# Expert pages at fixed places, fp16 page products in pairs, a plain store

**Trace summary.** The page is one execution under the profiler, slowest core; times in us unless marked ns, Lnnn a source line. Parts: engine busy times, 40 slices in busy tenths (PEclk is TensorE's granted clock), DMA queues, the critical chain, the costliest instruction groups (busy, mean ns, idle before and its releaser), DMA issues. The chain is left out here.

```text
span 515.0 us, 8292 instructions
## 1 busy us (share of the span) xinstructions
PE 407.3 (79%) x2461; PEld 257.1 (50%) x2461; DVE 295.3 (57%) x755; ACT 226.1 (44%) x441; POOL 133.1 (26%) x135
## 2 busy tenths in 40 slices
PE   0027959999999999994999994687612999999990
PEld 0005646666666666652555553444211666666650
DVE  4899896675766757502687766698550223333320
ACT  0148756566666666601765632855300222222220
POOL 6640330000000000004100001036570465555561
PEclk9999989999999999998999997788755555555555
DMA  7840000000000000003999930225222466666542
GB/s 228 232 4 0 1 1 1 2 1 0 1 0 1 0 1 1 0 1 90 215 227 274 104 82 16 90 72 155 77 92 87 67 97 95 110 92 112 87 48 30
DMA packets 50994, 36.00 MB, mean 70 GB/s; under 512 B 21222, under 2 KB 48497, under 8 KB 50958
## 3 DMA queue, kind: packets, MB, share of 16 engines
q1 hardware_dynamic: 43166, 25.41, 22.6%
q0 software_dynamic: 7792, 10.14, 12.3%
HBM read 15.47 MB, written 20.07 MB: 69 GB/s over the span
## 5 line engine op out<-in xcount | busy, mean ns | idle before, releaser
L263 PE MATMUL h_ps<-at,xhl 128*128 (+1 forms) x800 | 149.7, 337 | 0.1
L302 ACT ACTIVATE at<-build_ps 128x500 f32 (+1 forms) x160 | 103.9, 730 | 63.0 <-PE build_ps L256 62.7
L263 PEld LDWEIGHTS h_ps<-at,xhl 128*128 (+1 forms) x800 | 76.0, 99 | 49.4 <-issue 3.1
L226 DVE TENSOR_TENSOR zoh<-iota,z 128x1008 f16<-128x1008 f16 x80 | 56.6, 708 | 45.0 <-PE build_ps L256 44.7
L1553 POOL DMA_INDIRECT out_dram<-og,ids x40 | 62.8, 1571 | 48.3 <-DVE ids L1672 48.0
L256 PE MATMUL build_ps<-zoh,soh 128*128 128x126 f16 x640 | 54.2, 232 | 12.6 <-DVE soh L226 11.3
L1671 DVE TENSOR_SCALAR og<-d_ps 128x256 f32<-128x256 f32 x40 | 17.0, 425 | 74.3 <-PE d_ps L1601 74.3
L256 PEld LDWEIGHTS build_ps<-zoh,soh 128*128 128x128 f16 x640 | 45.6, 104 | 25.1 <-DVE soh L226 11.1
L226 DVE TENSOR_TENSOR soh<-iota,slo 128x1024 f16<-128x1024 f16 x80 | 57.1, 714 | 0.0
L1601 PE MATMUL d_ps<-wc,hg 65*128 65x256 f32 x80 | 48.5, 713 | 0.0
L1630 ACT ACTIVATE xgT<-t_ps 128x256 f32<-128x256 f32 x40 | 15.3, 384 | 71.6 <-PE t_ps L1583 71.6
(11 more groups left out here) (192 smaller groups left out, 445.5 us busy)
## 6 DMA issues: line engine op xcount, KB each, us to landing
by_expert<-zeros SPq DMA_DIRECT2D x1, 7168.0 KB, 42.1
xg<-by_expert SPq DMA_DIRECT2D x20, 257.0 KB, 2.8
xt<-in_x_dram SPq DMA_DIRECT2D x4, 640.0 KB, 5.3
out_dram<-xt SPq DMA_DIRECT2D x4, 640.0 KB
ew<-in_L_ffn_W_dram SPq DMA_DIRECT2D x1, 2048.0 KB, 21.0
w<-in_L_gnn_W_dram SPq DMA_DIRECT2D x2, 512.0 KB, 7.5
out_dram<-zeros SPq DMA_DIRECT2D x1, 1024.0 KB, 21.1
out_dram<-og,ids POOLq DMA_INDIRECT x40, 3.9
```

What stands on the lines that cost most here:

```text
L226: dve.tensor_tensor(to[:, u].rearrange("p b (i two) -> p b i two", two=2), iota16[:, 0:n].rearrange("p (i two) -> p i two", two=2).unsquee ...
L263: last = pe_.matmul(self.h_ps[:, g % 2, k, 0:GN], xhl[:, bass.ds(t, 1), part, k * P:(k + 1) * P].rearrange("p a b -> p (a b)"), self.at[:, ...
L302: act_.activation(to.rearrange("p t (b r) -> p b t r", r=W), fr.rearrange("p b (t r) -> p b t r", r=W), ACT.Copy).then_inc(self.s_at, 1)
```

**Timings so far.**

- median of 3 runs: 516.83 us (515.83 to 518.37)
- span of the profiled execution: 515.0 us
- PE busy: 407.3 us (79%)
- DVE busy: 295.3 us (57%)
- ACT busy: 226.1 us (44%)
- POOL busy: 133.1 us (26%)

**Reference program.**

```python
x = x + _L0_gnn_ref(_layernorm(x), src, dst, ...)
# _L0_ffn_ref on xf = _layernorm(x):
logits = xf @ router_w.T + router_b
idx = jnp.argmax(logits, axis=-1)
w1t = jnp.take(W1, idx, axis=0)            # 256 x 64 for each token
h = jnp.einsum('nd,ndh->nh', xf, w1t) + jnp.take(b1, idx, axis=0)
h = jax.nn.relu(h)
w2t = jnp.take(W2, idx, axis=0)            # 64 x 256
out = jnp.einsum('nh,nhd->nd', h, w2t) + jnp.take(b2, idx, axis=0)
x = x + jax.nn.relu(out)
```

**Patch.** Every expert has one page at a fixed place, and four slots, chosen at run time, take the second page of experts with more than 128 tokens; a slow general path (left out below) serves any other case. The scattered row is now the raw residual sum with the token's two normalising numbers and its own number; normalising is repeated on the loaded page, and the residual is added there, so the page is stored without accumulation and the output is not written ahead. The page products become three fp16 products each, in 18 pairs of pages. The expert weights are split into high and low halves during the two-layer network, in six chunks of 2048 columns, and their bounds are summed. The pages that no token fills are preset during the edge sums instead of during the two-layer network. Loops of the network over groups are unrolled. The pages run in the router's block, without a block boundary between.

```diff
-    by_expert = nc.dram_tensor("by_expert", [CHUNKS * P, DW], F32, kind="Internal").ap()
+    by_expert = nc.dram_tensor("by_expert", [NE * STRIDE * P, XW], F32, kind="Internal").ap()
...
# edge sums, SP
+                for page in range(2):
+                    sp.dma_start(page_of.rearrange("p (e c) d -> p e c d", c=STRIDE)[:, :, page, :],
+                                 nobody[:].unsqueeze(1).broadcast_to([P, NE, XW])).then_inc(s_pages, 16)
...
# two-layer network, SP (before: one load of all expert weights, fill of all pages)
-                sp.dma_start(pages_of[:, :, 0:D], zeros[:].unsqueeze(1).broadcast_to([P, CHUNKS, D]))\
-                  .then_inc(s_zeroed, 16)
+                for c in range(ECH):
+                    n, raw = raw_of(c)
+                    if c >= 3:
+                        sp.wait_ge(s_elo, c - 2)
+                        sp.wait_ge(s_esq, c - 2)
...
# two-layer network, ScalarE
+                def expert_high(c):
+                    n, raw = raw_of(c)
+                    act.wait_ge(s_raw[c], 16 if c < C1S else 32)
+                    act.wait_ge(s_ezero, 5)
+                    act_.activation(halves_of(c)[0], shaped(c, raw), ACT.Square,
+                                    accum_out=esq[0:n, c:c + 1]).then_inc(s_esq, 1)
+                    act.wait_ge(s_esq, c + 1)
+                    act_.activation(halves_of(c)[0], shaped(c, raw), ACT.Copy,
+                                    scale=W1S if c < C1S else W2S).then_inc(s_ehi, 1)
...
+                for g in range(GROUPS):
+                    relu(g, g % 2, g >= 2)
+                    if g + 2 < GROUPS:
+                        high(g + 2, g % 2, True)
+                    if 1 <= g <= ECH:
+                        expert_high(g - 1)
+                    if g == ECH:
+                        expert_bias()
...
# router, GpSimd
-                            xs[0:n, t, :], None).then_inc(s_disp, 16)
+                            xt[0:n, t, :], None).then_inc(s_disp, 16)
...
+                for j in range(NPR):
+                    i = j % RING
+                    pool.wait_ge(s_og, j + 1)
+                    for q in range(PAIR):
+                        pool_.indirect_dma_start(
+                            out, bass.IndirectOffsetOnAxis(ap=xg[:, i, q, ID:XW].bitcast(I32), axis=0),
+                            og[:, i, q, :], None, bounds_check=N - 1, oob_is_err=False).then_inc(s_st[i], 16)
...
# pages, TensorE
+                def turn(j):
+                    pe.wait_ge(s_pn, PAIR * (j + 1))
+                    if j >= 2:
+                        pe.wait_ge(s_xl, j - 1)
+                    for k in range(KD):
+                        for q in range(PAIR):
+                            last = pe_.transpose(...)
...
+                    for q in range(PAIR):
+                        we, _, be, e = weights_of(j * PAIR + q)
+                        to = u_ps[:, j % 2, q * P:(q + 1) * P]
+                        pe_.matmul(to, be[:, e:e + 2, :].rearrange("p e h -> p (e h)"), one_row[:], start=True,
+                                   stop=False, skip_group_check=True)
+                        for k in range(KD):
+                            for part, x_ in ((0, xh), (0, xl), (1, xh)):
+                                last = pe_.matmul(to, we[:, part, k, e:e + 2, :].rearrange("p e h -> p (e h)"),
+                                                  x_[:, j % 2, k, q, :], start=False,
+                                                  stop=(k == KD - 1 and part == 1), skip_group_check=True)
...
+                        for n, (h_, part) in enumerate(((hh, 0), (hh, 1), (hl, 0))):
+                            last = pe_.matmul(d_ps[:, (j % 2) * PAIR + q, 0:D], h_[:, j % 2, q * P:(q + 1) * P],
+                                              we[:, part, e, :], start=(n == 0), stop=(n == 2))
...
# pages, ScalarE
+                for j in range(NPR + 3):
+                    if j < NPR:
+                        normalise_page(j)
+                    if 1 <= j <= NPR:
+                        high_page(j - 1)
+                    if 2 <= j <= NPR + 1:
+                        relu_page(j - 2)
+                    if 3 <= j:
+                        out_page(j - 3)
...
# pages, VectorE
+                extra_slots()
+                for j in range(NPR + 2):
+                    if j < NPR:
+                        low_page(j)
+                    if 1 <= j <= NPR:
+                        hid_page(j - 1)
+                    if 2 <= j:
+                        out_page(j - 2)
```

More of the change, by code:

```diff
@@ L33 @@
 GN = STEPS * BPS * W
-SLOTS = 8
-SPARE_ROWS = SLOTS * P
+SPARE_ROWS = 8 * P
+XS2 = 2048.0
+W1S = 4096.0
+B1S = 256.0
+HS2 = 16.0
+W2S = 256.0
+W1_SQUARES = 225.0
+W2_SQUARES = 62500.0
+EXTRA = 4
+PAIR = 2
+RING = 4
 def ceil_div(a, b):
@@ new lines, in gnn_moe_kernel @@
+            low_row = sb("low_row", [2, 2], F32, ctx)
+            s_raw = [sem(f"expert_raw{c}", ctx) for c in range(ECH)]
+            s_eb = sem("expert_bias_in", ctx)
+            s_ezero = sem("expert_padding_zeroed", ctx)
+            s_ehi = sem("expert_high_ready", ctx)
+            s_elo = sem("expert_low_ready", ctx)
+            s_esq = sem("expert_squares_summed", ctx)
+            s_ebx = sem("expert_bias_scaled", ctx)
+            block = ctx.enter_context(nc.Block())
+            EPC1 = ECW // (KD * EH)
@@ new lines, in gnn_moe_kernel, with raw_of, halves_of @@
+            EPC2 = ECW // D
+            C1S = NE // EPC1
+            def raw_of(c):
+                base = (c % 3) * ECW
+                if c < C1S:
+                    return P, xflat[:, base:base + ECW]
+                return EH + 1, xflat[0:EH + 1, base:base + ECW]
+            def halves_of(c):
+                if c < C1S:
+                    es = slice(c * EPC1, (c + 1) * EPC1)
+                    return [e1[:, part, :, es, :].rearrange("p k e h -> p e k h") for part in range(2)]
+                es = slice((c - C1S) * EPC2, (c - C1S + 1) * EPC2)
+                return [e2[:, part, es, :] for part in range(2)]
@@ L770, in gnn_moe_kernel @@
+                sp.wait_ge(s_elo, 4)
+                sp.wait_ge(s_esq, 4)
+                sp.dma_start(ebraw, eb1.rearrange("(a e) h -> a (e h)", a=1).broadcast_to([2, NE * EH]))\
+                  .then_inc(s_eb, 16)
+                for c in range(ECH):
+                    sp.wait_ge(s_raw[c], 16 if c < C1S else 32)
+                sp.wait_ge(s_eb, 16)
             PRODUCTS = ((0, 0), (0, 1), (1, 0))
@@ L799, in _ @@
                 up(0, 0, False)
[L800 to L810, removed]
+                for g in range(1, GROUPS):
+                    up(g, g % 2, True)
+                    down(g - 1, (g - 1) % 2, g >= 2)
                 pe.wait_ge(s_broken, 1)
                 pe_.matmul(up_ps[0:1, 0, 0:1], brokenp[:], ones32[:], start=True, stop=True).then_inc(s_over, 1)
-                down(GROUPS - 1, 1, True)
+                down(GROUPS - 1, (GROUPS - 1) % 2, True)
             @block.scalar
             def _(act):
+                def expert_high(c):
[7 more added lines that the diff above has]
+                                    scale=W1S if c < C1S else W2S).then_inc(s_ehi, 1)
                 def high(g, u, wait):
@@ L908, in check_bounds, with expert_low, expert_bias_rows @@
                     dve.tensor_reduce(brokenp[:], broken[:], AX.X, ALU.add).then_inc(s_broken, 1)
+                def expert_low(c):
+                    n, raw = raw_of(c)
+                    hi, lo = halves_of(c)
+                    vec.wait_ge(s_ehi, c + 1)
+                    if c < C1S:
+                        for k in range(KD):
+                            last = dve.scalar_tensor_tensor(out=lo[:, :, k], in0=shaped(c, raw)[:, :, k], scalar=W1S,
+                                                            in1=hi[:, :, k], op0=ALU.mult, op1=ALU.subtract)
+                    else:
+                        last = dve.scalar_tensor_tensor(out=lo, in0=shaped(c, raw), scalar=W2S, in1=hi, op0=ALU.mult,
+                                                        op1=ALU.subtract)
+                    last.then_inc(s_elo, 1)
+                def expert_bias_rows():
+                    vec.wait_ge(s_ezero, 5)
+                    vec.wait_ge(s_ebx, 2)
+                    dve.scalar_tensor_tensor(out=b1rows, in0=b1rows,
+                                             scalar=low_row[:, 1:2], in1=ebraw, op0=ALU.mult, op1=ALU.add)
                 low(0, 0)
                 low(1, 1)
[L912 to L926, removed]
+                for g in range(GROUPS):
+                    low_hid(g, g % 2)
+                    if 1 <= g < GROUPS - 1:
+                        keep(g - 1, (g - 1) % 2, GN)
+                    if g + 2 < GROUPS:
+                        low(g + 2, g % 2)
+                    if 1 <= g <= ECH:
+                        expert_low(g - 1)
+                expert_bias_rows()
                 check_bounds()
@@ L1053, in gnn_moe_kernel @@
```

(227 more changed lines are left out.)

593 lines of the change are left out of this document (276 added, 317 removed).

**Forecast.** TensorE at half clock was taken to bound the kernel from about 396 us to the end. Sum: 516.8 - 34 (pages) + 12 (network) - 5 (ahead of the pages) = 490 us, range 473 to 507.

**After the run.** Slower: a run takes 14.6% more time than it did.

The kernel with the change took 592.2 us (median of 4 runs, 590.47 to 594.0) against 517.12 us before (median of 4, 515.83 to 518.37): a ratio of 1.1456, 95% interval 1.1421 to 1.1492. It is slower by 14.6%, and the forecast was 490 us.

A forecast was written before the change was run, and what follows sets the result against it.

The forecast's parts named there:

- The page stage: From about 396 us to the end: 18 pairs replace 40 pages of 105 us and take about 71 us, 34 less.
- TensorE then needs 4.2 us a pair, some 4.5 with waits: 81 us: Page pairs at half clock: four fp32 transposes at 1.27 us each plus fp16 products of 2.9 us.
- the alternative of 3.2 to 3.7 us for the other engines: Page pairs at full clock: ScalarE, VectorE and GpSimd bind through two stores, 58 to 67 us in all.
- The price of TensorE's work: Page pairs: transposes and fp16 products priced by columns at half clock, 4.2 us a pair on TensorE.
- its clock: TensorE in the page pairs: the fp16 stream may bring the full clock, as in the network's stretch (0.93).
- The way to the other side: Half clock, five-engine loop of two buffers at 6 us a pair (108 us), network 18 us longer: about 533 us; slower 0.06.
- The network: Two-layer network: splitting expert weights adds two ScalarE passes (3.8 us) in each of six groups, plus three bias passes: 12 us longer.
- The stretch from the network to the pages: Ahead of the pages: the page table's chain and block boundary go, dispatch by GpSimd stays, 5 us less.
- The fill of the page buffer: The large fill moves into the aggregation, whose DMA queues are idle; no time of its own in the sum.

**Why the prediction was wrong.**

The main cause of the loss is a wait that the new page stage makes: with four load buffers, the load of a pair of pages waits for the store of the pair four before, and ScalarE, which works in order, waits for that load ahead of the output step that the next store needs. One turn of this circle takes 11.04 us, passes one pair, and 14 of 18 pairs wait for it. The page stage went from 111.5 to 182.6 us, 71.1 of the 75.6 us lost. Three runs show it. With eight load buffers instead of four, which needed another place for them and no other change, the kernel took 492.4 us; with five, 516.4 us; with four and ScalarE's normalising step moved behind its output step, 540.6 us; against 592.2 us as the change stood.

**The page stage, forecast 34 us shorter (105 to about 71 us): wrong, it was 71.1 us longer.** The step that failed is "TensorE then needs 4.2 us a pair, some 4.5 with waits: 81 us", and with it the alternative of 3.2 to 3.7 us for the other engines. Both are the busy time of the fullest engine and assume that the buffers let it stay full; measured were 11.04 us a pair with TensorE busy for some 20 us of 50. The stores were counted only by GpSimd's time to issue them, and the loads not at all. What was left out could be read from the code of the change: the load waits on the store four pairs back, and the list of ScalarE's steps has the normalising of pair j ahead of the output step of pair j - 3. Between the two there is room for one pair. That this is dear could have been read from the kernel before, by these rows of its profile (the last number is the median us from the start of the issue to the landing):

```profile
xg<-by_expert SPq DMA_DIRECT2D x20, 257.0 KB, 2.8
...
out_dram<-og,ids POOLq DMA_INDIRECT x40, 3.9
```

A load at 2.8 us, the issue of the pair's first store at 1.6 us and the second store's 3.9 us come to 8.3 us for one turn, an estimate made afterwards and without a step of ScalarE or VectorE in it. That is already twice the 4.2 us of TensorE.

**The price of TensorE's work: right; its clock: not as hoped.** 4.2 us a pair was forecast from the columns at the half clock, and with eight load buffers a pair passed in 4.07 us with TensorE busy for 20 us of 20 at 0.50. But the "about 71 us" of the forecast lay between 81 us at that clock and 58 to 67 us at the full one. The clock of the page stage was 0.50 in every profile, and with eight load buffers the stage took 84 us, by the cut that gives 111.5 us before: 27.4 us less, where 34 were forecast. So without the circle, too, this term was some 7 us off.

**The way to the other side: right in kind, too small.** The forecast named a loop of five engines and two buffers at 6 us a pair and a total of 533 us. The loop that bound had the two transfers in it and the four load buffers around it, and 11 us instead of 6.

**The network, forecast 12 us longer: the size right, 13.5 us, the way to it wrong.** The forecast let ScalarE's two passes in each of six groups, 3.8 us against under 3 us free, hold up TensorE, and added three passes over the bias rows. In the groups the passes cost nothing, though ScalarE was busy for 44.84 of 45 us then: from the first group's products to those of the last but one TensorE took 48.72 us in both kernels. Of the growth 13.3 us lie behind that: TensorE idle for 10.70 us, while ScalarE's three bias passes (5.9 us together) and the split of the last chunk stand ahead of the last group's work and VectorE's pass of 2.3 us ahead of a check that TensorE waits for, and then 2.6 us more for its last 24 products, at a mean granted clock of 0.62. How the 10.70 us divide among these was read from the timeline and not tested by a run. That it came near 12 is in good part luck.

**The stretch from the network to the pages, forecast 5 us shorter: it was 11 us shorter,** 80.7 to 69.7 us. From the end of the last scatter's issue to the first load it went from 6.9 to 4.2 us, without the block boundary; the rest lies in the router, which is without the page table and its counts by GpSimd now, but no run took it apart.

**The fill of the page buffer, forecast as hidden in the edge sums: right.** What lies ahead of the network's first product took 243.3 us before and 244.8 us after, and 242.8 to 243.7 us in the three other profiles with the same fill.

That the kernel took 492.4 us with eight load buffers, where 490 were forecast, does not bear out the sum: misses cancel in it. In that profile the page stage was 27.4 us shorter than before (forecast 34), the network 13.4 us longer (12), and the stretch between them 10.0 us shorter (5). One of its four executions took 474.9 us, at a mean granted clock of 0.898 instead of 0.841 to 0.850.

**What to carry to other kernels.**

Where a buffer is filled by a transfer that waits for another transfer out of the same ring, count the pairs in flight before counting any engine: ring length minus how far the engine that waits for the load runs ahead of the step that frees a buffer. One turn of the circle, with both landings in it, divided by that number is the time of a pair, and it must lie below the fullest engine's: here 11 us for one pair with a ring of four, 11.4 us for two with five, and with eight, which let in five, TensorE's 4.07 us a pair bound instead. On an engine that works in order, put the wait for a far-off transfer behind the work that this transfer itself depends on; where buffers can be added, add them.

**What was not expected of the hardware.**

In this circle of 11.04 us the landings weigh more than any engine: 1.33 us from the end of the second store's issue (447.71 us) to the next load's start, and 2.66 us from there to ScalarE's start, 4.0 us together, beside 2.3 us for GpSimd's two issues, while the DMA engines are busy for about 15% of the time. The median from issue to landing of the plain indirect stores is 2.3 us in the profile, against 3.9 us for the accumulating ones before. The Trainium skill's page "DMA: Bandwidth & Descriptors", section "Anatomy of one DMA — SWDGE (gpsimd) path", gives a transfer from GpSimd a fixed part of about 2.0 us beside its bytes; the 2.3 us here agree. How much of the 3.9 us is the accumulation is open, as the DMA engines were also busier then, 0.59 of the page stage; at 0.31, with eight load buffers and plain stores, the median was 2.6 us, and GpSimd's time for a store 1040 ns, between the 999 and 1572 ns of the other two.

TensorE stayed at the half clock through page stages in which its records show no gap: 20 us of 20 at 0.50 in two windows with eight load buffers, with fp16 products for most of the work, as before with fp32 (50 us of 50). Ahead of the stage it had been idle for 15.9 us, and for 13.6 us in the kernel before. The network's fp16 products had the full clock (1.00 from 255 to 300 us; 4.22 us for 24 products of 400 columns). Of the four executions with eight load buffers, one took 474.9 us at a mean granted clock of 0.898, the others 492.4 to 496.8 us at 0.841 to 0.850; no trace of the quick one was at hand, so which stretch got the full clock in it is open.
